# Queries of two heads at a time through their 64 features, and a subtraction moved from GpSimd to VectorE

**Trace summary.** The page is one execution under the profiler, slowest core; times in us unless marked ns, Lnnn a source line. Parts: engine busy times, 40 slices in busy tenths (PEclk is TensorE's granted clock), DMA queues, the critical chain, the costliest instruction groups (busy, mean ns, idle before and its releaser), DMA issues. The chain is left out here.

```text
span 1103.0 us, 16265 instructions
## 1 busy us (share of the span) xinstructions
PE 1006.7 (91%) x5607; PEld 839.7 (76%) x5607; DVE 579.6 (53%) x1087; ACT 394.7 (36%) x924; POOL 418.9 (38%) x448
## 2 busy tenths in 40 slices
PE   4999995699999986599999999999999799999988
PEld 3777774587777774388888898776777699999987
DVE  6333335888888873555445523234885433333335
ACT  2111113766666651642234214444243122222111
POOL 1666674433334412200000030314742778894041
PEclk9999998899999998599999999999999999999999
DMA  5566651211111102124222102422011746673142
GB/s 184 177 198 197 199 186 57 87 35 34 40 39 39 37 12 77 39 78 141 88 76 71 45 10 71 145 65 91 2 57 70 238 162 190 208 237 95 39 144 96
DMA packets 79436, 111.77 MB, mean 101 GB/s; under 512 B 9152, under 2 KB 47040, under 8 KB 79360
## 3 DMA queue, kind: packets, MB, share of 16 engines
q1 hardware_dynamic: 70752, 91.36, 26.2%
q10 hardware_dynamic: 6048, 11.01, 3.0%
q0 software_dynamic: 2560, 8.39, 2.3%
HBM read 83.91 MB, written 26.82 MB: 100 GB/s over the span
## 5 line engine op out<-in xcount | busy, mean ns | idle before, releaser
L43 PE MATMUL psum<-second_xT_hi,mlp_w_hi 128*128 128x512 f32 x272 | 107.7, 396 | 9.5 <-DVE mix_wo_lo L1437 5.7
L44 PE MATMUL psum<-second_xT_lo,mlp_w_hi 128*128 128x512 f32 x272 | 106.9, 393 | 0.0
L45 PE MATMUL psum<-second_xT_hi,mlp_w_lo 128*128 128x512 f32 x272 | 106.8, 393 | 0.0
L951 POOL TENSOR_TENSOR all_x<-all_x,mlp_raw 128x512 f32<-128x512 f32 x8 | 10.1, 1294 | 185.7 <-DVE all_x L1449 185.7
L1962 ACT ACTIVATE moe_s<-psum 128x352 f32<-128x352 f32 x39 | 18.1, 465 | 162.8 <-PE psum L45 139.3
L43 PEld LDWEIGHTS psum<-second_xT_hi,mlp_w_hi 128*128 128x128 f32 x272 | 51.6, 190 | 22.4 <-DVE mix_wo_lo L1437 6.1
L619 POOL TENSOR_TENSOR att_kv<-q_rows,att_kv 128x256 fp32r<-128x256 f32 x32 | 23.7, 739 | 115.4 <-ACT att_kv L711 115.4
L2028 DVE TENSOR_TENSOR moe_hT_lo<-psum,moe_hT_hi 128x384 fp32r<-128x384 f32 x39 | 21.8, 559 | 85.7 <-ACT moe_hT_hi L1968 85.7
L513 DVE COPY q_q<-psum 128x512 f32<-128x512 f32 x32 | 22.1, 692 | 74.8 <-PE psum L45 74.8
L1406 ACT ACTIVATE mlp_s<-psum,mlp_side 128x512 f32<-128x512 f32 x32 | 22.0, 686 | 110.3 <-PE psum L45 110.3
L1449 DVE TENSOR_TENSOR all_x<-all_x,psum 128x512 f32<-128x512 f32 x64 | 44.0, 687 | 33.0 <-PE psum L45 32.3
(11 more groups left out here) (304 smaller groups left out, 3032.3 us busy)
## 6 DMA issues: line engine op xcount, KB each, us to landing
kv_all<-all_x SPq DMA_DIRECT2D x32, 256.0 KB
mlp_raw<-in_fc SPq DMA_DIRECT2D x16, 512.0 KB, 4.7
far_raw<-in_eg SPq DMA_DIRECT2D x10, 704.0 KB
far_raw<-in_eu SPq DMA_DIRECT2D x10, 704.0 KB, 4.2
slot_rows<-mix_W SPq DMA_DIRECT2D x23, 256.0 KB, 5.8
slot_out<-far_rows ACTq DMA_DIRECT2D x23, 256.0 KB, 2.5
far_raw<-in_ed SPq DMA_DIRECT2D x10, 512.0 KB, 4.2
far_rows<-slot_rows ACTq DMA_DIRECT2D x19, 256.0 KB, 2.9
```

Source lines behind the costliest of these rows:

```text
L43: e.matmul(out, hi_l, hi_r, start=first, stop=False)
L44: e.matmul(out, hi_l, lo_r, start=False, stop=False)
L45: return e.matmul(out, lo_l, hi_r, start=False, stop=last)
L951: pool.tensor_tensor(g["x"][:, t, :], g["x"][:, t, :], b2, ALU.add).then_inc(x_plus, 1)
```

**Starting point.**

- median of 3 runs: 1096.36 us (1094.99 to 1099.37)
- the profiled execution's own time: 1104.78 us
- its span: 1103.0 us
- mean granted clock of TensorE: 0.974
- busy share of the span: TensorE, VectorE, ScalarE, GpSimd: 91%, 53%, 36%, 38%
- TensorE by tenths in 40 slices of 27.6 us: 4999995699999986599999999999999799999988
- GpSimd by the same slices: 1666674433334412200000030314742778894041

**Computes.**

```python
q_hk = (hidden_q @ Wq.T).reshape(b, s, H, K)               # H = 16, K = 128
q_big = jnp.einsum('bshk,hkq->bshq', q_hk, w_kc_q)         # q: 384
kv_rope = kv_c * cos[None] + _rotate_half(kv_c) * sin[None]
q_r = jnp.einsum('bshq,hqr->bhsr', q_big, W_qr)            # r: 64
k_r = jnp.einsum('bld,hdr->bhlr', kv_rope, W_kr)           # d: 128
scores = jnp.einsum('bhsr,bhlr->bhsl', q_r, k_r)
attn = jax.nn.softmax(scores, axis=-1)
ctx_c = jnp.einsum('bhsl,bld->bhsd', attn, kv_rope)
ctx_lat = jnp.einsum('bhsd,hkd->bshk', ctx_c, w_kc_kv)
out = ctx_lat.reshape(b, s, H * K) @ Wo.T
```

**Change tried.** Queries no longer go through one 512 x 128 matrix per head. For a pair of heads, the query weights are folded to N (128 x 64 per head) and A (512 x 64 per head, the two heads side by side as 128 columns). One projection of A gives the 64 features of both heads; these are split into high and low parts and taken to the 128 context dimensions by a second product with the key weights, 64 rows per head, the two heads in the upper and lower half of the array and in two banks. The subtraction of the last context row goes to VectorE (`less_tail`), and ScalarE takes over the high part of G and half of the query copies. Weights and A have one buffer each in place of two, context transposes one bank in place of two, and some tiles are placed in memory that other tiles use later.

```diff
+        wqr, N = last[:, 0:2 * QC, :].rearrange("p (u c) r -> p u c r", u=2), last[:, 2 * QC:2 * QC + 2, :]
+        A_hi, A_lo = n.sb("A_hi", [P, DC, 2 * R], F32R), n.sb("A_lo", [P, DC, 2 * R], F32R)
...
# gpsimd
                 pool.tensor_tensor(kvr, kvr, turn[:], ALU.add).then_inc(rot_sum, 1)
-                pool.wait_ge(rot_sum, b + 1)
-                pool.tensor_tensor(kvr, kvr, tailb[:, p:p + 1, :].to_broadcast([P, 2, P]),
-                                   ALU.subtract).then_inc(rot, 1)
...
# sync
+            load_n(0)
+            load_a(0)
+            sp.dma_start(sinb, d["sin_main"]).then_inc(tables, 16)
+            load_g(0)
             sp.wait_ge(g["tail_stored"], 16)
+            load_n(1)
+            load_a(1)
+            sp.wait_ge(norm.normed, TT)
+            sp.dma_start(cosb, d["cos_main"]).then_inc(tables, 16)
             load_context(0)
             load_context(1)
+            for p in range(NP):
+                contexts(BPP * p)
+                if p + 2 < NP:
+                    load_n(p + 2)
+                contexts(BPP * p + 1)
+                contexts(BPP * p + 2)
+                if p + 2 < NP:
+                    load_a(p + 2)
+                contexts(BPP * p + 3)
+                if p + 1 < NP:
+                    load_g(p + 1)
...
# tensor
+            def fold_n(p):
+                pe.wait_ge(n_in, 48 * (p + 1))
+                wait(pe, n_kept, p)
+                for u in range(2):
+                    for c in range(QC):
+                        m = pe.matmul(psum[:, NB, u * R:(u + 1) * R], kcqT[:, u, c, :], wqr[:, u, c, :], start=(c == 0), stop=(c == QC - 1))
+                m.then_inc(n_ready, 1)
+            def fold_a(p):
...
+                for u in range(2):
+                    for c in range(DC):
+                        o = c * 2 * R + u * R
+                        m = pe.matmul(psum[:, AB, o:o + R], wq[:, u, c * P:(c + 1) * P], N[:, u, :], start=True, stop=True)
+                m.then_inc(a_ready, 1)
+            def features(p, half):
...
+                for c in range(DC):
+                    m = passes(pe, psum[:, RB + half, :], A_hi[:, c, :], A_lo[:, c, :], xT_hi[:, c, cols], xT_lo[:, c, cols],
+                               c == 0, c == DC - 1)
+                m.then_inc(r_ready, 1)
+            def queries(p, half):
+                pe.wait_ge(k_kept, p + 1)
+                pe.wait_ge(r_kept, 2 * p + half + 1)
+                for u in range(2):
+                    wait(pe, q_kept[u], 2 * p + half)
+                for i, (k, r) in enumerate(((k_hi, r_hi), (k_hi, r_lo), (k_lo, r_hi))):
+                    for u in range(2):
+                        own = slice(u * R, (u + 1) * R)
+                        m = pe.matmul(psum[:, XB + u, :], k[own, p % 2, :], r[own, half, :], start=(i == 0), stop=(i == 2))
                 m.then_inc(q_ready, 1)
...
+            for p in range(NP):
+                features(p, 0)
+                if p + 1 < NP:
+                    fold_n(p + 1)
+                turn_context(BPP * p)
+                features(p, 1)
+                turn_context(BPP * p + 1)
+                if p + 1 < NP:
+                    fold_a(p + 1)
+                queries(p, 0)
+                fold_g(2 * p)
+                turn_context(BPP * p + 2)
+                queries(p, 1)
+                fold_g(2 * p + 1)
+                turn_context(BPP * p + 3)
...
# vector
+            def less_tail(b):
+                if b < B:
+                    kvr = kvx[:, b % KVB, 0, :, :]
+                    v.wait_ge(rot_sum, b + 1)
+                    v.tensor_tensor(kvr, kvr, tailb[:, b % 2:b % 2 + 1, :].to_broadcast([P, 2, P]), ALU.subtract).then_inc(rot, 1)
+            for p in range(NP):
+                split_features(p, 0)
+                if p + 1 < NP:
+                    keep_n(p + 1)
+                less_tail(BPP * p + 1)
+                split_features(p, 1)
+                if p + 1 < NP:
+                    split_a(p + 1)
+                less_tail(BPP * p + 2)
+                keep_queries(p, 0)
+                split_g(2 * p)
+                less_tail(BPP * p + 3)
+                keep_queries(p, 1)
+                split_g(2 * p + 1)
+                less_tail(BPP * p + 4)
```

More of the change, by code:

```diff
@@ L283, in phase_heads @@
     psum, x, xT_hi, xT_lo, ident = g["psum"], g["x"], g["xT_hi"], g["xT_lo"], g["ident"]
-    M1, M2, CB, GB, QB, KT = 0, 1, 2, 3, 4, 6
-    BPH = B // H
+    NB, AB, XB, RB, KT, GB = 0, 1, 2, 4, 6, 7
+    NP = H // 2
+    BPP = B // NP
     with ExitStack() as ctx:
@@ L291, in phase_heads @@
         kcqT = n.sb("kcqT", [P, 2, QC, P])
-        wqr = n.sb("wqr", [P, 2, QC, R])
-        wkrT = n.sb("wkrT", [R, 2, P])
+        wkr = n.sb("wkr", [2 * R, P])
         kckv = n.sb("kckv", [P, 2, P])
         woT = n.sb("woT", [P, 2, D])
[L296 to L301, removed]
+        last = q[:, TT:, (H - 2) * S:]
+        wqr, N = last[:, 0:2 * QC, :].rearrange("p (u c) r -> p u c r", u=2), last[:, 2 * QC:2 * QC + 2, :]
+        A_hi, A_lo = n.sb("A_hi", [P, DC, 2 * R], F32R), n.sb("A_lo", [P, DC, 2 * R], F32R)
+        k_hi, k_lo = n.sb("k_hi", [2 * R, 2, P], F32R), n.sb("k_lo", [2 * R, 2, P], F32R)
+        r_hi, r_lo = n.sb("r_hi", [2 * R, NHALF, HALF], F32R), n.sb("r_lo", [2 * R, NHALF, HALF], F32R)
+        raw = n.sb("raw", [P, 2, 2, P])
+        sinb, turn = (a[:].rearrange("p (c k) -> p c k", k=P) for a in (cols, rows))
+        cosb = x[:, 3, 2 * P:4 * P].rearrange("p (c k) -> p c k", k=P)
         tailb = x[:, 3, 0:2 * P].rearrange("p (u k) -> p u k", k=P)
@@ L305, in phase_heads @@
         kvx = x[:, 4:TT, :].rearrange("p u (a c k) -> p u a c k", a=2, k=P)
[L306 to L310, removed]
+        n_in, a_in, g_in = n.sem("n_in"), n.sem("a_in"), n.sem("g_in")
+        n_ready, n_kept, a_ready, a_hi_kept, a_kept = (n.sem(k) for k in ("n_ready", "n_kept", "a_ready", "a_hi_kept", "a_kept"))
+        k_hi_kept, k_kept = n.sem("k_hi_kept"), n.sem("k_kept")
+        r_ready, r_hi_kept, r_kept = n.sem("r_ready"), n.sem("r_hi_kept"), n.sem("r_kept")
+        g_ready, g_hi_kept, g_kept = (n.sem(k) for k in ("g_ready", "g_hi_kept", "g_kept"))
+        q_ready, q_kept = n.sem("q_ready"), [n.sem(f"q_kept{u}") for u in range(2)]
         tables, raw_in = n.sem("tables"), [n.sem(f"raw_in{p}") for p in range(2)]
-        rot_mid, rot_read, rot_sum, rot = (n.sem(x) for x in ("rot_mid", "rot_read", "rot_sum", "rot"))
+        rot_mid, rot_read, rot_sum, rot = (n.sem(k) for k in ("rot_mid", "rot_read", "rot_sum", "rot"))
         kvT_ready, kvT_ok = n.sem("kvT_ready"), n.sem("kvT_ok")
@@ L334, in _, with load_n, load_a, load_g @@
                 pool.tensor_tensor(kvr, kvr, turn[:], ALU.add).then_inc(rot_sum, 1)
-                pool.wait_ge(rot_sum, b + 1)
-                pool.tensor_tensor(kvr, kvr, tailb[:, p:p + 1, :].to_broadcast([P, 2, P]),
-                                   ALU.subtract).then_inc(rot, 1)
         @block.sync
         def _(sp):
[L341 to L349, removed]
+            def load_n(p):
+                wait(sp, n_ready, p)
+                sp.dma_start(kcqT[:], d["kcqT"][2 * p:2 * p + 2].rearrange("u p c k -> p u c k")).then_inc(n_in, 16)
+                for u in range(2):
+                    sp.dma_start(wqr[:, u, :, :], d["wqr"][2 * p + u]).then_inc(n_in, 16)
+            def load_a(p):
+                wait(sp, a_ready, p)
+                sp.dma_start(wq[:], d["wq"][2 * p * P:(2 * p + 2) * P, :].rearrange("(u k) j -> k u j", u=2)).then_inc(a_in, 16)
+                wait(sp, k_kept, p)
+                sp.dma_start(wkr[:], d["wkrT"][2 * p:2 * p + 2].rearrange("u r k -> (u r) k")).then_inc(a_in, 16)
+            def load_g(p):
+                wait(sp, g_ready, 2 * p)
+                sp.dma_start(kckv[:], d["kckv"][2 * p:2 * p + 2].rearrange("u p k -> p u k")).then_inc(g_in, 16)
+                sp.dma_start(woT[:], d["woT"][2 * p * P:(2 * p + 2) * P, :].rearrange("(u k) j -> k u j", u=2)).then_inc(g_in, 16)
             def load_context(b):
@@ L355, in load_context @@
                 sp.dma_start(raw[:, p, :, :], d["ctx"][b, 0:2 * P, :].rearrange("(c p) k -> p c k", p=P)).then_inc(raw_in[p], 16)
-                sp.wait_ge(norm.normed, TT)
                 wait(sp, rot, b - 1)
@@ L365, in store_context, with contexts @@
                 sp.dma_start(d["kv_all"][b], kvx[:, u, :, :, :].rearrange("p a c k -> p (a c k)")).then_inc(kv_out[u], 16)
[L366 to L369, removed]
+            def contexts(b):
+                if b + 2 < B:
+                    load_context(b + 2)
+                if b >= 2:
+                    store_context(b - 2)
+            load_n(0)
+            load_a(0)
+            sp.dma_start(sinb, d["sin_main"]).then_inc(tables, 16)
+            load_g(0)
             sp.wait_ge(g["tail_stored"], 16)
+            load_n(1)
+            load_a(1)
+            sp.wait_ge(norm.normed, TT)
+            sp.dma_start(cosb, d["cos_main"]).then_inc(tables, 16)
```

(131 more changed lines are left out.)

**Forecast.** The prediction took TensorE to bound the heads stage: 3.7 us less work a pair, 30 us for eight pairs, minus 3 us for late contexts, from 1096 to 1069 us, range 1055 to 1084; overlap could add up to 11 us.

**Outcome.** Change in run time: -1.7%.

The changed kernel takes 1077.59 us (median of 4 runs, 1076.53 to 1081.28) beside 1096.24 us for the kernel before: ratio 0.9832 with a 95% interval of 0.98 to 0.9863, so 18.7 us less, between 15 and 22. The forecast was 1069 with a range of 1055 to 1084.

What follows compares the result with a forecast made beforehand.

Steps and rivals of the forecast that it cites:

- TensorE bounds the stage: Heads stage, about 25 to 174 us: TensorE bounds it, busy all 30 us between 90 and 120 at full clock.
- The work that is removed: TensorE, per pair of heads: fewer matmuls and shorter folds save 3.7 us, 30 in all; overlap up to 11 more.
- what the prediction counted as certain: TensorE in the heads stage: 30 us saved over eight pairs even if the two heads' half-height matmuls do not overlap.
- What is taken off: Heads stage: 3 us lost to transfers needing near 240 GB/s against 188, and to a later first context.
- The reason given for the late contexts: Contexts must come every 3.7 us instead of 4.7, so transfers would have to run near 240 GB/s against 188.
- The way to the other side: Context loop: SyncE waits for folds, subtract sits behind splits; 5 us a context, about 1107 us; slower by over 0.5%: 0.05.
- later first context: Start of the heads stage: the first context comes later, priced within the 3 us taken off.
- The subtract on VectorE: Context loop: VectorE's added subtract is well inside its idle time; GpSimd loses one of five operations.

**Why the forecast held, and which of its terms were off.**

The kernel became 18.7 us faster because TensorE, which bounded the stage of the heads without a gap, has 37 us less to do there (145.9 us of work before, 108.7 after). That it is not 37 us faster is because TensorE now waits 15.6 us in the stage, most of it for contexts that come in a loop through VectorE, SyncE, a transfer and GpSimd, and because its clock fell to half near two of these waits.

The forecast added two terms: 30 us less work, and 3 us back for late contexts, from 1096 to 1069. In the profiled execution the terms measured about 37 and 21. Their errors, 7 and 18 us, partly cancel, and that the time of 1077.6 lies inside the range of 1055 to 1084 owes something to that.

- **TensorE bounds the stage** was right for the kernel before. Between 90 and 120 us it was busy for all 30 us (the stage ended at 171.4 us, not at the 174 that the prediction read), and taking an operation off GpSimd alone changed nothing: the kernel before with only the subtract moved took 1095.78 us beside 1095.78.
- **The work that is removed** was put at 3.7 us for a pair of heads, 30 us in all, and up to 11 more if the two heads' matmuls of 64 rows overlap. It measured 37.2 us, 4.6 a pair. The overlap is real: six query matmuls take 0.90 us, and 1.58 us when both heads use the same 64 rows, which put 8.2 us of work back into the stage. The rest, 29 us, is what the prediction counted as certain. The Trainium skill, "TensorEngine Tiling (Array Packing)", section Tiling Modes, says that tiles of 64 rows run matmuls in parallel; the trace agrees with these two numbers.
- **What is taken off** was put at 3 us, for late contexts and a later first one. This is the term that was mis-sized. TensorE was idle for 15.6 us in the stage against 0.6 before: 13.5 for contexts, 1.8 for copies of queries. Half clock cost another 5.0 us, which the forecast left out, and the first projection came 1.2 us later. The sum is then 37.2 - 15.0 - 5.0 - 1.2 = 16.0 us, and the attention did start 15.4 us earlier in the profiled execution, the slowest of four. The 1.2 us belong to that execution and not to the change: the fold ahead of the first projection took 3.5 us in it and 1.90 us in three executions of variants with the same program up to there, which began 2 to 3 us earlier than the kernel before.
- **The reason given for the late contexts** was that the transfers would have to run near 240 GB/s. They did run at 238, and that rate was no ceiling: they ran at 229 GB/s between 60 and 120 us with only the store put first, and at 247 when the load of the last row also no longer waited for the subtract (it then went to a spare place, so later contexts subtracted an older row). With that, TensorE's wait for contexts fell from 13.0 to 7.8 us and the attention started 6.7 us earlier. So what held the contexts is in large part the order of release: subtract, load of the last row for the context two ahead, landing, rotation, subtract, 8.2 us for two contexts where TensorE's work leaves 6.8. From that load's issue to the rotation's start pass 5.3 of these 8.2 us, and in single stretches of 5 us the transfers ran at 316 and 340 GB/s with the DMA engines 0.97 and 0.98 busy; whether the queue at such peaks lengthens the loop was not tested. Putting the store ahead of that load had moved only the name of the wait, from the store (42.8 us of GpSimd's time) to the last row (54.0), and left TensorE's 13 us. Of the remaining 7.8 us, 3.6 are the first context's; the rest was not followed further.
- **The way to the other side**, contexts at 5 us each because SyncE waits in order for folds and the subtract sits behind VectorE's splits, and so a kernel of 1107 us, did not come: 32 contexts in a stage of 129.3 us are 4.0 us each, and VectorE waited for GpSimd at 23 of its 32 subtracts. But the first half of its mechanism shows at the start. SyncE waited 3.3 us for a fold before it loaded the second pair's weights, the first context's load behind them began at 26.5 us in place of 14.2, and TensorE waited 2.6 us for that context. The forecast's "later first context" was right, and priced too low together with the rest.
- **The subtract on VectorE** was forecast to be harmless, and it was of no use: with it back on GpSimd the changed kernel took 1073.93 us beside 1077.59. The ratios' intervals, 0.9782 to 0.9828 and 0.98 to 0.9863, overlap, so whether the move costs something stays open. GpSimd's 0.74 us or VectorE's 0.42 us and a hand-over stand in the same loop.
- **The clock** was not in the forecast. From the end of a wait of 2.6 us for the first context the granted clock read 0.50, the 1.2 GHz level, and the fold that takes 1.90 us at full clock took 3.10 us at the start of a second such stretch, after a wait of 2.0 us. All five experiments on the changed kernel had the first stretch; only two had another one inside the stage, which may be part of why executions of one kernel differ by 5 us or more. A wait of 2.3 us in between was followed by full clock, so the waits are where the clock can fall, and what decides it stays open. The Trainium skill, "TensorE: Matmul & The Clock Gate", section HAM oscillation — how this bites in real kernels, tells of waits for transfers after which TensorE runs at half rate; the trace agrees for two waits of TensorE, with 5.0 us lost here, and not for the one of 2.3 us.

**What to carry to other kernels.**

When an engine that is busy without a gap gets a quarter less work, ask for every buffer that feeds it how long one trip round its loop takes (release, issue, landing, work, release) and divide by the number of buffers; that length can become the next bound before the transfer rate does, as here with 8.2 us for two contexts against 6.8 us of work. A wait that names a transfer may only name the last of several issued together. Moving that one only moved the name of the wait here; taking away what SyncE waited for before the issue showed that the loop was meant. Price the first gaps in TensorE's work above their length: here 15.6 us of them came with 5.0 us of half clock.

**What the runs showed of the hardware that was not expected.**

- Matmuls of 64 rows in different halves of the array overlap even when three of one half are issued before three of the other, 0.90 us for six either way, and they start in pairs: the two first ones together span 0.51 us, as long as one (0.49 to 0.50), though one was issued first and the other fourth. In order of issue, an estimate from steps of 0.235 us gives about 1.2 us for the six.
- The length of a wait does not tell whether the clock falls. A wait of TensorE of 2.0 us was followed by 6.8 us at half clock (118.2 to 125.0), one of 2.3 us in the same execution by none. With both heads in one half the clock stood at 0.50 from about 56.5 to 70.2, although TensorE was busy for all 14 us from 56 to 70.
